# Gated attention output computed with the dimension on partitions, gates spread by DMA, softmax weights scaled on ScalarE

### Which function is being tuned?

```python
def _moe_attn(x, Wq, Wk, Wv, Wo, Wsel_v, Wsel_o):
    q = _rope(jnp.einsum('bsd,hdp->bhsp', x, Wq))
    k = _rope(jnp.einsum('bsd,hdp->bhsp', x, Wk))
    gv = _gate(x, Wsel_v)
    v = jnp.einsum('bsd,bhse,hedp->bhsp', x, gv, Wv)
    att = jax.nn.softmax(jnp.einsum('bhsp,bhtp->bhst', q, k) / np.sqrt(P), axis=-1)
    o = jnp.einsum('bhst,bhtp->bhsp', att, v)
    go = _gate(x, Wsel_o)
    return jnp.einsum('bhsp,bhse,hepd->bsd', o, go, Wo)
```

### What was edited?

The output product is turned round: the values, written twice side by side (v_twice), are the stationary matrix and the transposed weights move, so the result has twice 64 dimensions on the partitions and 128 tokens in the columns. The gates are transposed once (goT), stored to DRAM and read back for each head repeated over 64 partitions (gT). VectorE multiplies result and gates to uT_f in the layout that the projection wants; ScalarE takes its high part and GpSimd its low part, and the transposes of the gated output are gone. Since tokens are no longer on partitions there, the inverted sum is applied earlier: ScalarE scales the weights before they are transposed. The output weights now come in three slots, head by head, and the wait of the weight transposes is for the scaled weights. Declarations of tiles and semaphores and the hooks for the last tokens' gates are left out here.

```diff
-WEIGHTS_AFTER, INVERTED_AFTER, OUTPUT_AFTER, TURNED_AFTER, PROJECTED_AFTER = 1, 2, 3, 4, 5
+WEIGHTS_AFTER, INVERTED_AFTER, OUTPUT_AFTER, SPLIT_AFTER, PROJECTED_AFTER = 1, 1, 3, 4, 5
+GATE_SLOTS, WO_SLOTS, VALUE_SLOTS = 2, 3, 4
...
-            sp.dma_start(wo[:].rearrange("p a d -> p (a d)"), ins["wo"]).then_inc(s["loaded_last"], 16)
+
+            def load_wo(h):
+                sp.dma_start(wo[:, h % WO_SLOTS, :], ins["wo"][:, h * CH * D:(h + 1) * CH * D]).then_inc(wo_loaded(h), 16)
+
+            def store_gates(i, columns):
+                sp.wait_ge(s["goT_ready"], i + 1)
+                sp.dma_start(gates_dram[:, columns], goT[:, columns]).then_inc(s["go_stored"], 16)
+
+            def load_gates(h, columns, sem_):
+                rows_ = gates_dram[h * E:(h + 1) * E, columns].rearrange("(c e) q -> e c q", e=2)
+                for e in range(2):
+                    sp.dma_start(gT[e * PD:(e + 1) * PD, h % GATE_SLOTS, :, columns],
+                                 rows_[e].partition_broadcast(PD)).then_inc(sem_, 16)
+
+            for h in range(WO_SLOTS):
+                load_wo(h)
+            known_tokens = slice(0, KNOWN * P)
+            for i, columns in enumerate((known_tokens, LAST_TOKENS)):
+                store_gates(i, columns)
+                sp.wait_ge(s["go_stored"], 16 * (i + 1))
+                for h in range(GATE_SLOTS):
+                    load_gates(h, columns, gT_loaded(h) if i else s["gT_known"])
+            for h in range(H):
+                if h + WO_SLOTS < H:
+                    sp.wait_ge(s["wo_split"], h + 1)
+                    load_wo(h + WO_SLOTS)
+                if h + GATE_SLOTS < H:
+                    sp.wait_ge(s["u_ready"], ST * (h + 1))
+                    load_gates(h + GATE_SLOTS, slice(0, S), gT_loaded(h))
...
-            def split_output(h):
+            def output_high(h):
+
+                pool.wait_ge(wo_loaded(h), 16 * (h // WO_SLOTS + 1))
+                copy(whi[:, h * CH * D:(h + 1) * CH * D], wo[:, h % WO_SLOTS, :]).then_inc(s["wo_high"], 1)
+
+            def output_low(h):
 
                 part = slice(h * CH * D, (h + 1) * CH * D)
-                own.done(copy(whi[:, part], wo[:, h, :]))
-                nc.gpsimd.tensor_tensor(wlo[:, part], wo[:, h, :], whi[:, part].bitcast(F32), ALU.subtract)\
+                pool.wait_ge(s["wo_high"], h + 1)
+                nc.gpsimd.tensor_tensor(wlo[:, part], wo[:, h % WO_SLOTS, :], whi[:, part].bitcast(F32), ALU.subtract)\
                     .then_inc(s["wo_split"], 1)
 
-            for h in range(H):
-
+            def value_sum(h):
+
+                twice = v_twice[:, h % VALUE_SLOTS, :, :, :]
+                if h >= VALUE_SLOTS:
+                    pool.wait_ge(s["o_mm"], ST * (h - VALUE_SLOTS + 1))
+                own.count(copy(twice[:, 0:KNOWN, :, :], v_all[:, h, :, :].unsqueeze(2).to_broadcast([P, KNOWN, 2, PD])))
                 pool.wait_ge(s["vm_ready"], h + 1)
                 for half_of in (E // 2, E // 4):
                     op(vm[:, 0:half_of, :], vm[:, 0:half_of, :], vm[:, half_of:2 * half_of, :], ALU.add)
-                nc.gpsimd.tensor_tensor(v_all[:, h, KNOWN, :], vm[:, 0, :], vm[:, 1, :], ALU.add).then_inc(s["v_ready"], 1)
-                if h == 0:
-                    pool.wait_ge(s["loaded_last"], 16)
-                else:
-                    split_output(h - 1)
-            split_output(H - 1)
+                a, b = (vm[:, i, :].unsqueeze(1).to_broadcast([P, 2, PD]) for i in range(2))
+                nc.gpsimd.tensor_tensor(twice[:, KNOWN, :, :], a, b, ALU.add).then_inc(s["v_ready"], 1)
+
+            def gated_low(unit):
+
+                pool.wait_ge(s["uT_sb"], unit + 1)
+                pair, side = unit // 2 % 2, unit % 2
+                nc.gpsimd.tensor_tensor(uT_lo[:, pair, :, side, :], uT_f[:, unit % 2, :, :],
+                                        uT_hi[:, pair, :, side, :].bitcast(F32), ALU.subtract).then_inc(s["uT_low"], 1)
+
+            for hp in range(PAIRS):
+                ending = hp == PAIRS - 1
+                for t in range(UNITS + (HEAD_SLOTS if ending else 0)):
+                    unit = hp * UNITS + t - SPLIT_AFTER
+                    if 0 <= unit < PAIRS * UNITS:
+                        gated_low(unit)
+                    if hp == 0 and t == 0:
+                        value_sum(0)
+                    if hp == 0 and t == 1:
+                        value_sum(1)
+                        output_high(0)
+                        output_low(0)
+                    if t in T_VALUES and not ending:
+                        value_sum(2 * (hp + 1) + T_VALUES.index(t))
+                    if t in (3, 5):
+                        (output_high if t == 3 else output_low)(2 * hp + 1)
+                    if t in (6, 7) and not ending:
+                        (output_high if t == 6 else output_low)(2 * hp + 2)
...
-                    i = t - TURNED_AFTER
+                    i = t - SPLIT_AFTER
                     if i < UNITS and (not first or i >= 0):
-                        act.wait_ge(s["u_transposed"], base + i + 1)
+                        act.wait_ge(s["u_ready"], base + i + 1)
                         if i % 2 == 0 and (not first or i >= 4):
 
                             act.wait_ge(s["y_mm"], base + i - 2)
-                        nc.scalar.copy(uT_hi[:, i // 2 % 2, :, i % 2, :], bank[3 + i % 2][:].rearrange("p (c t) -> p c t", c=CH))\
-                          .then_inc(s["uT_sb"], 1)
+                        nc.scalar.copy(uT_hi[:, i // 2 % 2, :, i % 2, :], uT_f[:, i % 2, :, :]).then_inc(s["uT_sb"], 1)
+                    i = t - INVERTED_AFTER
+                    if i < UNITS and (not first or i >= 0):
+                        act.wait_ge(s["sum_inverted"], base + i + 1)
+                        nc.scalar.mul(probs[:, i % 2, :], probs[:, i % 2, :], srec[:, i % UNITS:i % UNITS + 1])\
+                          .then_inc(s["s_normal"], 1)
...
+            def turned_gates(i, columns, turned):
+
+                act.wait_ge(s["go_turned"], i + 1)
+                nc.scalar.copy(goT[:, columns], turned).then_inc(s["goT_ready"], 1)
+
+            turned_gates(0, slice(0, KNOWN * P), bank[4][:, 0:KNOWN * P])
...
-                        dve.wait_ge(s["sum_inverted"], base + i + 1)
                         if not first or i >= 2:
-                            dve.wait_ge(s["u_transposed"], base + i - 1)
+                            dve.wait_ge(s["uT_low"], base + i - 1)
 
                         h = (hp if i >= 0 else hp - 1) * 2 + head
-                        g = go[:, st, bass.ds(h * E, E)].unsqueeze(2).to_broadcast([P, E, PD])
-                        o = bank[5][:, 0:PD].unsqueeze(1).to_broadcast([P, E, PD])
-                        nc.vector.scalar_tensor_tensor(u_sb[:, i % 2, :, :], o, srec[:, i % UNITS:i % UNITS + 1], g,
-                                                       ALU.mult, ALU.mult).then_inc(s["u_ready"], 1)
-                    i = t - TURNED_AFTER
-                    if i < UNITS and (not first or i >= 0):
-                        dve.wait_ge(s["uT_sb"], base + i + 1)
-                        pair, side_ = i // 2 % 2, i % 2
-                        nc.vector.tensor_tensor(uT_lo[:, pair, :, side_, :], bank[3 + i % 2][:].rearrange("p (c t) -> p c t", c=CH),
-                                                uT_hi[:, pair, :, side_, :].bitcast(F32), ALU.subtract)\
-                            .then_inc(s["uT_low"], 1)
+                        if h >= GATE_SLOTS:
+                            dve.wait_ge(gT_loaded(h), 32 * (h // GATE_SLOTS + 1))
+                        elif st == KNOWN:
+                            dve.wait_ge(gT_loaded(h), 32)
+                        else:
+                            dve.wait_ge(s["gT_known"], 32 * GATE_SLOTS)
+                        o = output_bank(i)[:, 0:P].unsqueeze(1).to_broadcast([P, CH, P])
+                        nc.vector.tensor_tensor(uT_f[:, i % 2, :, :], o, gT[:, h % GATE_SLOTS, :, st * P:(st + 1) * P], ALU.mult)\
+                            .then_inc(s["u_ready"], 1)
...
+                        if not first or i >= 2:
+                            pe.wait_ge(s["u_ready"], base + i - 1)
+                        elif i:
+                            pe.wait_ge(s["goT_ready"], 2)
                         for j in range(ST):
-                            last = nc.tensor.matmul(
-                                bank[5][:, 0:PD], pT[:, i % 2, j * P:(j + 1) * P],
-                                v_all[:, 2 * hpi + head, j, :],
-                                start=j == 0, stop=j == ST - 1)
+                            v = v_twice[:, (2 * hpi + head) % VALUE_SLOTS, j, :, :].rearrange("p a r -> p (a r)")
+                            last = nc.tensor.matmul(output_bank(i)[:, 0:P], v, pT[:, i % 2, j * P:(j + 1) * P],
+                                                    start=j == 0, stop=j == ST - 1)
                         last.then_inc(s["o_mm"], 1)
```

(70 more changed lines are left out.)

### What did one profiled run look like?

The page is one execution under the profiler, slowest core; times in us unless marked ns, Lnnn a source line. Parts: engine busy times, 40 slices in busy tenths (PEclk is TensorE's granted clock), DMA queues, the critical chain, the costliest instruction groups (busy, mean ns, idle before and its releaser), DMA issues.

```text
span 712.8 us, 18188 instructions; the slowest of 8 cores (710.6 to 712.9 us)
## 1 busy us (share of the span) xinstructions
PE 596.5 (84%) x3997; PEld 477.9 (67%) x3997; DVE 645.4 (91%) x5456; ACT 516.2 (72%) x2194; POOL 311.5 (44%) x590
## 2 busy tenths in 40 slices
PE   4466657899986789997679999779999999999996
PEld 2344445666654566665456666658999999999986
DVE  2799999999999999999999999789888888888866
ACT  2788888788887888888778888446576676675742
POOL 1454453667664266666426666425304214215001
PEclk9999999999999999999999999979999999999998
DMA  4122217000000000000000000000000000000000
GB/s 108 32 75 75 61 30 252 1 3 2 1 2 1 3 1 2 2 2 2 2 0 2 2 2 2 1 1 1 2 1 1 2 1 1 1 2 2 1 2 16
DMA packets 5819, 12.53 MB, mean 18 GB/s; under 512 B 976, under 2 KB 2640, under 8 KB 5584
## 3 DMA queue, kind: packets, MB, share of 16 engines
q1 hardware_dynamic: 5712, 11.37, 5.8%
HBM read 11.10 MB, written 0.26 MB: 16 GB/s over the span
## 4 chain that ended last, share of the span: by engine, by line
DVE 55%; PE 37%; POOL 3%; issue 2%; ACT 2%; DMA 1%; POOLq 0%; DVEq 0%; ACTq 0%
DVE terms L1009 10%; PE bank L1279 9%; DVE terms L976 9%; DVE bank L986 8%; PE bank L1585 8%; DVE k_scores L1001 7%; PE bank L1612 6%; DVE terms L989 6%; DVE terms L996 5%; DVE coeffs L1014 4%; PE bank L1625 2%; PE bank L1626 2%; PE bank L1392 2%; PE bank L1539 2%; PE bank L1443 2%
## 5 line engine op out<-in xcount | busy, mean ns | idle before, releaser
L1372 PE MATMUL bank<-base_scores,raw 32*32 32x31 f32 (+15 forms) x896 | 131.2, 230 | 85.0 <-DVE raw L996 69.4
L1372 PEld LDWEIGHTS bank<-base_scores,raw 32*32 32x32 f32 x896 | 79.2, 135 | 157.8 <-DVE raw L996 141.3
L714 ACT ACTIVATE bank<-k_scores,shift 32x32 f32<-32x32 f32 x448 | 140.0, 313 | 53.2 <-DVE k_scores L1001 38.9
L723 ACT ACTIVATE k_scores<-bank,coeffs 32x31 f32<-32x31 f32 (+1 forms) x448 | 121.4, 271 | 16.2 <-PE bank L1372 5.9
L1009 DVE CUSTOM_DVE_ANT_0 terms<-k_scores,bank 32x32 f32<-32x32 f32 x446 | 113.5, 254 | 1.6 <-ACT k_scores L723 0.4
L1001 DVE SCALAR_TENSOR_TENSOR k_scores<-bank,score,shift 32x1 f32<-32x1 f32 x447 | 91.0, 204 | 0.0
L976 DVE CUSTOM_DVE_ANT_0 terms<-k_scores,bank 32x32 f32<-32x32 f32 x447 | 88.7, 198 | 0.0
L989 DVE CUSTOM_DVE_ANT_0 terms<-k_scores,bank 32x32 f32<-32x32 f32 x447 | 80.2, 179 | 0.0
L450 POOL TENSOR_TENSOR vm<-vm 128x256 f32<-128x256 f32 (+1 forms) x32 | 19.1, 597 | 132.3 <-DVE vm L1112 131.0
L996 DVE CUSTOM_DVE_ANT_0 terms<-coeffs,bank 32x32 f32<-32x32 f32 x448 | 76.3, 170 | 0.0
L865 ACT COPY pT<-bank 128x512 f32<-128x512 f32 x64 | 37.4, 585 | 53.6 <-PE bank L1279 53.3
(11 more groups left out here) (254 smaller groups left out, 1729.1 us busy)
## 6 DMA issues: line engine op xcount, KB each, us to landing
wraw<-in_wsplit SPq DMA_DIRECT2D x21, 256.0 KB, 2.8
wo<-in_wo SPq DMA_DIRECT2D x1, 4096.0 KB, 17.3
rows<-in_rows SPq DMA_DIRECT2D x1, 320.0 KB, 4.9
xs<-in_x SPq DMA_DIRECT2D x1, 256.0 KB, 3.6
w<-in_w SPq DMA_DIRECT2D x1, 256.0 KB, 5.8
out<-probs SPq DMA_DIRECT2D x2, 128.0 KB, 1.8
attn_rows<-in_attn_rows SPq DMA_DIRECT2D x1, 128.0 KB, 4.6
wsel<-in_wsel SPq DMA_DIRECT2D x1, 128.0 KB, 4.7
```

Of the source, the lines that this page charges most:

```text
L714: nc.scalar.activation(by_slot(e_row[n % 2]), row(m, u), ACT.Exp, bias=shift[:, n % 2:n % 2 + 1], scale=-1.0, accum_out=z_row[n % 2]).then ...
L723: nc.scalar.activation(key_block(m)[:, u, after(u):], column_bank[:, 0:ROWS - after(u)], ACT.Identity, scale=coeffs[:, m % 2, 1, c:c + 1]) ...
L1372: nc.tensor.matmul(column_bank[:, 0:ROWS - after(u)], raw[:, n % 4, 0:1].to_broadcast([KEYS, KEYS]), base_scores[:, m % 2, after(u):ROWS], ...
```

### How fast was the old version?

| | before |
|---|---|
| median of 3 runs | 714.66 us (714.63 to 714.8) |
| the profiled execution's own time | 714.72 us |
| its span, slowest core | 712.9 us |
| granted clock, cores | 0.990 to 0.995 |
| PE busy over the span | 596.5 us (84%) |
| DVE busy | 645.4 us (91%) |
| ACT busy | 516.2 us (72%) |
| POOL busy | 311.5 us (44%) |

### Did it help?

The edit cost 4.1% of the run time.

The changed kernel takes 744.59 us (742.73 to 745.45), the kernel before 714.73 beside it: ratio 1.0414, 95% interval 1.0394 to 1.0434. It is 29.9 us slower, where 13 were forecast, and lies above the range.

What follows compares the result with a forecast made beforehand. TensorE bounded the kernel before, 27.3 us a pair; after, the scaling loop's 26.1 us plus 1.0, 0.4 and 1.5 made 29.0. That is 1.7 us times 8, about 14 us slower: 728 us, 8 times in 10 between 708 and 742.

Steps and rivals of the forecast that it cites:

- TensorE bounds the stretch before: In the changed stretch TensorE is busy for all 27.30 us of a pair, eight units of 3.41 us.
- The wider output product: On TensorE, the output product moves 128 columns instead of 64, estimated at 0.1 us more a unit.
- The loop of 3.26 us: Scaling, TensorE transposes, pT copy, exponential, uT_hi copy, scaling again: 3.26 us a unit, 26.1 us a pair.
- Key copies and high parts: In ScalarE's queue on top of the loop: two key copies 1.0 us a pair, unhidden high parts 0.4.
- reciprocals 1.5 late: Behind a rotation on VectorE the reciprocal reaches ScalarE 0.75 us late, twice a pair, 1.5 us.
- 1.7 us times 8: Each pair of heads takes 29.0 us against 27.3; over 8 pairs, about 14 us slower.
- under 1 us for the start and end together: GpSimd's low-part split, gate transfers, first gate transposes and last units hide or cost under 1 us together.
- the forecast gain of 25 us on TensorE: Without the gated output's transposes TensorE alone allows about 3.03 us a unit, some 25 us over 64 units.
- The prediction's other side: TensorE's extra work and VectorE's queue keep clear: loop near 3.15 us, pair near 26, about 704 us; faster 0.16.
- The gate transfers: Gate traffic by DMA should hide, or cost under 1 us together with the other small terms.

### Why the prediction had the direction right and the size wrong

**The main cause.** The change scales the softmax weights on ScalarE between the exponential and their transposes. With that scaling taken out of the changed kernel it took 713.25 us instead of 744.59; with it alone put into the kernel before, 738.78 instead of 714.42. Before, the inverted sum was applied two slots later, in the gating, and the trace shows no wait for it. Now the scaling (0.72 us), the transposes on TensorE, the copy of their result, the next exponential and the next scaling follow one another. Where VectorE is at a rotation, its reciprocal of the sum stands in this chain too. The engines idle for each other: TensorE is busy 25.3 of 29.5 us of a pair of heads, where it was busy all of 27.2. In one later pair it waited 6.6 us for scaled weights, in eight waits of up to 2.0 us.

**TensorE bounds the stretch before, and the change takes work off it: right, with less gained than forecast.** The prediction had 24.2 us a pair left for TensorE (eight units of 3.03). With the scaling taken out of the changed kernel it was busy 25.0. The wider output product cost 0.05 us a unit, not 0.1; what makes up the difference is not shown.

**The loop of 3.26 us: right in kind, its sum close partly by luck.** The prediction added up the steps from one exponential to the next, over the scaling and the transposes, to 3.26 us; the trace after has 3.22. Two steps were shorter than forecast (exponential to copy of uT_hi 0.68 us instead of 0.80, transposes to copy of pT 0.75 instead of 0.86), two longer (uT_hi to scaling 0.53 instead of 0.48, scaling to transposes 0.78 instead of 0.64). The scaling took 0.72 us, not 0.59. It reads its factor from SBUF; it took 0.10 us more than the copy of uT_hi from SBUF with 0.62. The Trainium skill, page "ScalarE: Activation LUTs", section "What ACT_TABLE_LOAD costs", says that each operand given as one value per partition adds about 93 ns, and the trace agrees. In a plain slot the loop alone costs next to nothing: with the scaling taken out, two such slots of a later pair still took 3.2 us each, filled with TensorE's own work. The scaling costs in the slots where TensorE has less to do or where more stands on the loop.

**Key copies and high parts 1.4 us a pair, reciprocals 1.5 late: right in kind, 0.9 us a pair too small.** These were the prediction's terms for what comes on top of the loop, 2.9 us. Over eight plain slots (25.8 us) a pair has 3.8 us: 1.7 in the slots with key copies and the one before, and 2.1 in the two slots with rotations, where ScalarE waited 1.0 and 0.7 us for the reciprocal and in one of them then had high parts to do. With the reciprocal moved ahead of the gating, 0.6 us earlier, the kernel took 734.24 us. A later pair was forecast at 29.0 us and measured at 29.5. The six middle pairs lost 12.9 us, where 10.2 were forecast, and the last 2.6 instead of 1.7.

**"1.7 us times 8", and under 1 us for the start and end together: this step failed.** It took the first pair for one like the others, at 1.7 us. The first pair lost 13.6 us on the slowest core (26.1 to 39.7), 12 us more than that. The sum came to 14 us, the medians differ by 29.9 and the two profiled executions by 28.0, so the first pair is most of what was missed. Three things meet in it:

- In the first pair the program puts the next pair's queries and values behind the transposes of the weights, not ahead of the scores. So the loop there also runs through them: scaling, transposes, queries, rotation, gating, reciprocal, scaling. ScalarE stood six times for a reciprocal, 10.8 us in all and up to 2.3 us at a time. With the scaling taken out of the changed kernel the first pair took 28.3 us. With the scaling alone in the kernel before it took 33.3, 7.2 more than before; with the reciprocal early in the changed kernel 34.8.
- The rotation's last operation adds two arrays in SBUF. It took 1.50 us while GpSimd worked, and 0.41 when GpSimd did not. From the first pair after the change:

```profile
498.83 1.28 POOL L680 TENSOR_TENSOR uT_lo<-uT_f,uT_hi 128x512 fp32r<-128x512 f32 x1 [0.78 <-ACT uT_hi L931]
498.89 1.50 DVE L1179 TENSOR_TENSOR qk_sb<-qk_sb,rot 128x256 f32<-128x256 f32 x1
...
500.92 0.15 DVE L1239 RECIPROCAL srec<-ssum 128x1 f32<-128x1 f32 x1
...
501.10 0.72 ACT L935 ACTIVATE probs<-probs,srec 128x512 f32<-128x512 f32 x1 [2.34 <-DVE srec L1239]
```

  VectorE's add starts just behind GpSimd's operation and ends 0.3 us after it. The low part of the gated output, moved to GpSimd, is what stands there. The first pair has two such adds: 1.49 and 1.50 us after the change, 0.66 and 1.22 in the kernel before, and 0.42 and 0.53 with the low part put back on VectorE. With that the kernel took 740.80 us and the first pair 37.1. The Trainium skill, page "SBUF — State Buffer", section "SBUF: two separate sides", says that a VectorE operation with two SBUF inputs and a GpSimd operation that reads SBUF take one pair of ports in turn, the later one blocked until the other ends, and this row agrees.
- TensorE's granted clock was at its lower level, 1.2 GHz, for longer. In the kernel before it was there at the start of the first pair too, but only until about 478 us. On the changed kernel's slowest core it stayed until about 485, a stretch in which TensorE idled 4.2 us ahead of the first transposes and 0.75 ahead of the second, and it came back twice, for about 3 us each, behind waits of 2 to 3 us. Before, and after the change, in the same four microseconds (columns: us, PE, PEld, DVE, ACT and POOL busy, granted clock, DMA share, GB/s):

```profile
480.00:484.00 4.00, 3.76 (x30) 3.36 (x29) 3.04 (x8) 1.86 (x6) 3.76 (x6) 1.00 0.00 0
```

```profile
480.00:484.00 4.00, 4.00 (x17) 3.60 (x17) 0.69 (x1) 1.53 (x4) 3.84 (x6) 0.50 0.06 16
```

  and three operations of the changed kernel, the last at the full clock:

```profile
479.79 1.11 PE L1364 MATMUL bank<-ident,probs 128*128 128x128 f32 x4 [0.75 <-ACT probs L935]
...
482.19 1.91 PE L1675 MATMUL bank<-pT,v_twice 128*128 128x128 f32 x8
...
508.40 1.06 PE L1675 MATMUL bank<-pT,v_twice 128*128 128x128 f32 x8
```

  1.91 us for an output product that takes 1.06 at the full clock. With unused products put into these waits, cores whose granted clock was 0.95 to 0.97 in the first pair took 34.2 to 35.3 us for it; the changed kernel's slowest core, at 0.76, took 39.7, its others, at 0.81 to 0.83, 36.3 to 37.4. So about 2 us are the clock's on most cores and 4 to 5.5 on the slowest. How the rest divides between the longer loop and the held-up rotation was not separated further.

**Where the forecast gain of 25 us on TensorE went.** Not into the scaling alone. Without it the changed kernel took 713.25 us, only 1.2 less than before, since the projection then waited for the low part on GpSimd, 1.27 us for what VectorE does in 0.69. With the low part on VectorE too it took 705.42, 9.5 less than before. A pair then took 26.0 us: TensorE was busy 25.0, 0.7 more than the forecast left it, and waited 1.0 for VectorE. The prediction's other side, 704 us, assumed that everything else keeps clear; even without any scaling it came only to 705.

**The gate transfers: rightly left out.** With the output weights they take 43% of the DMA engines' time in a later pair, and the kernel with them but without scaling was no slower than before.

### What carries over to other kernels?

Moving a per-row factor from behind a product to ahead of it can turn a value that nothing waited for into one that engines wait for in turn. Sum the loop from the starts in the trace, slot by slot, and hold it against what the busiest engine has to do in that slot, not against its mean. Here the bare loop, 3.22 us, was hardly longer than TensorE's own work in a plain slot; the loss came in the slots with less work for TensorE or with more on the loop, which took 3.5 to 4.3 us. The small operation on such a path (a reciprocal of 0.15 us) belongs first in its engine's queue. Cost the first round of a pipeline by itself: here its program order differed, the clock was not up, and the new loop was longest there, and it lost 13.6 us where 1.7 were forecast.

### What did the runs show of the hardware?

- A VectorE add of 128 x 256 with both operands in SBUF takes 0.41 us, and up to 1.50 when GpSimd is at an elementwise operation; the gating of 128 x 512 with an operand in PSUM kept its time (0.68 to 0.69 us, all 64 of them) beside a GpSimd busy two thirds of a pair.
- A product of four 128 x 128 fp32 blocks with 128 moving columns takes 0.89 us, with 64 columns 0.84: doubling the columns was all but free.
- The lower clock was seen on TensorE's records (an output product took 1.91 instead of 1.06 us), while ScalarE's copy of 128 x 512 in such a stretch kept its 0.59 us. The granted clock differed between cores of one run, 0.84 and 0.95 in the same program and the same pair of heads.
